# Decoder layer on one core: context products moved into slots 30 and 31, the last slots rearranged, and the last group's rows sent in one run

### Which function is being tuned?

```python
x = layernorm(x + attn(x))                    # (4, 512) tokens, 16 heads of 64, causal
# cross-attention: j_idx % n_q == i_idx leaves each query one key, so
# softmax gives 1 and the result is context @ Wv @ Wout + bout
x = layernorm(x + xattn(x, context))
logits = xf @ gate_w.T
topk_w, topk_i = jax.lax.top_k(softmax(logits), 2)
h = silu(jnp.einsum('nd,edh->neh', xf, up_w) + up_b)
ye = jnp.einsum('neh,ehd->ned', h, down_w) + down_b
y = jnp.einsum('ned,ne->nd', ye, comb) + silu(x @ sh_up_w + sh_up_b) @ sh_down_w + sh_down_b
x = layernorm(x + y)
```

### What was edited?

- The context products of the last group (`cross(G - 1, half)`) leave slot 32. The first half is issued behind slot 30, the second in the middle of slot 31, into banks 5 and 6; ScalarE copies the results into free space of the value buffer (`take_cross`, `crossed`), and VectorE adds from there.
- In slot 32's place stand the two pieces of the shared expert's first up product (`shared_up(0, ...)`), around the last `values`.
- The order of VectorE's work in slots 30 to 33 changes: no small parts between the row maxima of slot 30, attention outputs added earlier in slot 31, one `hidden_lo` in slot 33.
- The last group's logits go into bank 1, and their product waits for `silu_done` only; `rank(G - 1)` stands directly behind the first tile's up product.
- GpSimd sends group 2's rows 2 to 7 without waits between them, takes the targets of four tiles ahead of the last group's sends and of four more between them, issues those eight sends in one run, and keeps the targets eight tiles ahead of the scatters.

```diff
--- before.py
+++ after.py
@@ -55,6 +55,7 @@
 ALONE = 16
 MIDDLE = (((G - 1) * 2 * GROUP - EARLY * P) + NE * (P - 1)) // P
 PAD_AFTER = 9
+AHEAD = 4
 PIECES_AT = (8, 8, 10, 10)
 LOADS = tuple(range(0, EARLY, 4)) + tuple(range(EARLY, TILES, 4))
 XT_SPLITS = ((1, 0, 3), (1, 1, 4), (2, 0, 5), (2, 1, 6), (3, 0, 9), (3, 1, 10))
@@ -183,6 +184,7 @@
         scale_last = [[probs_t[:, t, slices(2 * c, P)] for c in range(2)] for t in range(2)]
         hid = [qkv[:, 0:2 * GROUP].rearrange("p (m n) -> p m n", m=2), probs[:, 0, :, :], probs[:, 1, :, :],
                qkv[:, 0:2 * GROUP].rearrange("p (m n) -> p m n", m=2)]
+        crossed = [vv[0][:, slices(half, 2), :] for half in range(2)]
         held = probs[:, :, :, :].rearrange("p a h n -> p (a h n)")
         marks = staged[:, 2 * GROUP:4 * GROUP]
         mark, marked = [marks[:, slices(i, EARLY * NE)].rearrange("p (t e) -> p t e", e=NE) for i in range(2)]
@@ -207,9 +209,9 @@
         pv_bank = bank[4]
         pj_bank = bank[5:7]
         fr_bank = bank[7]
-        cross_bank = [(bank[7], bank[7])] * (G - 1) + [(bank[7], bank[6])]
+        cross_bank = [(bank[7], bank[7])] * (G - 1) + [(bank[5], bank[6])]
         turn_bank = [(bank[7], bank[7])] * (G - 1) + [(bank[0], bank[1])]
-        route_bank = [bank[7]] * (G - 1) + [bank[6]]
+        route_bank = [bank[7]] * (G - 1) + [bank[1]]
         sup_bank = [bank[0:2], bank[2:4], bank[0:2]]
         sdn_bank = [bank[4:6], bank[6:8], bank[2:4], bank[5:6]]
         t_up, t_down = bank[0:2], bank[2:4]
@@ -272,6 +274,7 @@
                                                         sem("rows_ready"))
         sel_col_ready, sel_ready = sem("sel_col_ready"), sem("sel_ready")
         cross_done, cross_added = sem("cross_done"), sem("cross_added")
+        cross_taken = sem("cross_taken")
         shift2_ready, x2_half = sem("shift2_ready"), sem("x2_half")
         x2_ready, x2_tp, x2_t_ready, x2_split = sem("x2_ready"), sem("x2_tp"), sem("x2_t_ready"), sem("x2_split")
         x2_hi_ready, x2_split_last = sem("x2_hi_ready"), sem("x2_split_last")
@@ -684,35 +687,30 @@
                 send_in_slot(1, r)
                 for i in ((5, 6), (7,), (8, 9), (10, 11))[r]:
                     split_expert(i)
+            pool.wait_ge(probs_ready, 2 * (SLOTS - 3) + 1)
+            split_ctx(G - 1)
             split_expert(12)
-            split_expert(13)
             x2_lo(2)
-            split_ctx(G - 1)
-            split_expert(14)
-            split_expert(15)
+            for i in range(13, 16):
+                split_expert(i)
+            pool.wait_ge(probs_ready, 2 * (SLOTS - 1))
             send(2, 0)
-            pool.wait_ge(proj_o, 2 * UNITS - 3)
             send(2, 1)
+            pool.wait_ge(probs_ready, 2 * SLOTS)
             split_expert(16)
-            send(2, 2)
-            pool.wait_ge(pv_done, SLOTS - 1)
-            send(2, 3)
             split_expert(17)
-            send(2, 4)
-            for c in range(5, 2 * GT):
-                pool.wait_ge(up_done, 2 * (c - 4))
+            for c in range(2, 2 * GT):
                 send(2, c)
-            for i in range(XR):
+            for i in range(AHEAD):
                 target_of(i)
-            last_sends = {0: (2, 3), 1: (4, 5), 2: (6, 7)}
-            for c in range(2):
+            for c in range(2 * GT):
+                if c % 2 == 0:
+                    target_of(AHEAD + c // 2)
                 send(G - 1, c)
             for i in range(TILES):
-                if 0 < i <= TILES - XR:
-                    target_of(i + XR - 1)
+                if i + AHEAD + GT < TILES:
+                    target_of(i + AHEAD + GT)
                 send_y(i)
-                for c in last_sends.get(i, ()):
-                    send(G - 1, c)
             root_on_pool(ON_PE)
@@ -808,6 +806,8 @@
                             pe.wait_ge(o_added, s.u(2, -3))
                         elif s.p != SLOTS + 1:
                             pe.wait_ge(o_added, s.u(2, f - 1 - 4))
+                        if s.p == SLOTS - 1:
+                            pe.wait_ge(cross_taken, f - 1)
                         if f == 2:
                             pe.wait_ge(ot_ready, s.u(2, 0))
                             if s.go == 0:
@@ -883,14 +883,12 @@
                         pe.wait_ge(wvo_lo_ready, 1)
                         pe.wait_ge(rows_ready, NX + 1)
                         pe.wait_ge(sel_ready, 1)
-                    else:
+                    elif g < G - 1:
                         pe.wait_ge(place_ready, g)
-                    if g == G - 1:
-                        pe.wait_ge(count_taken, 1)
                 elif g < G - 1:
                     pe.wait_ge(cross_added, 2 * g + 1)
-                else:
-                    pe.wait_ge(o_added, 2 * UNITS - 2)
+                if g == G - 1:
+                    pe.wait_ge(o_added, 2 * UNITS - 5 + half)
                 for j in range(2):
                     o = cross_bank[g][half][:, slices(j, D)]
                     pe.matmul(o, sel[:, 0, :], rows[:, BOUT, :], start=True, stop=False)
@@ -916,7 +914,7 @@
                 pe.wait_ge(in_gate, 16)
                 pe.wait_ge(x2_t_ready, 2 * g + 2)
                 if g == G - 1:
-                    pe.wait_ge(shared_added, 4)
+                    pe.wait_ge(silu_done, 6)
                 for j in range(GT):
                     for k in range(KT):
                         mm = pe.matmul(route_bank[g][:, slices(j, NE)], x2_t[:, k, slices(j, P)], gate[:, k, :],
@@ -929,6 +927,8 @@
                     pe.wait_ge(tables_ready, 1)
                 if g < G - 1:
                     pe.wait_ge(logits_taken, g + 1)
+                else:
+                    pe.wait_ge(shared_added, 4)
                 o = fr_bank[:, 0:GT * NE]
                 here = chosen[:, slices(g, GT), :]
                 pe.matmul(o.rearrange("p (j e) -> p j e", j=GT), ones_b[:, :],
@@ -947,7 +947,7 @@
                                        start=(t == 0), stop=(t == g * GT + GT - 1))
                 mm.then_inc(rank_done, 1)
-            def shared_up(g):
+            def shared_up(g, ms=range(2)):
                 pe.wait_ge(x2_split, 2 * g + 2)
                 if g == 0:
                     pe.wait_ge(masked, 8 * SLOTS)
@@ -957,7 +957,7 @@
                     pe.wait_ge(pt_b, SLOTS)
                 elif g == 2:
                     pe.wait_ge(silu_done, 2)
-                for m in range(2):
+                for m in ms:
                     for k in range(KT):
                         c = slice(k * D + m * P, k * D + (m + 1) * P)
                         mm = three(pe, sup_bank[g][m][:, :], w_hi[:, NE, 0, c], w_lo[:, NE, 0, c],
@@ -968,7 +968,6 @@
                 half, m = divmod(n, 2)
                 if n == 0:
                     pe.wait_ge(x2_split_last, 2)
-                    pe.wait_ge(logits_taken, G)
                     pe.wait_ge(place_ready, G)
                     pe.wait_ge(count_taken, 2)
                 if n >= 2:
@@ -1023,6 +1022,8 @@
                 pe.wait_ge(xg_ready, i + 1)
                 if i < 2:
                     pe.wait_ge(silu_done, 6)
+                if i == 1:
+                    pe.wait_ge(logits_taken, G)
                 o = t_up[i % 2][:, 0:D]
                 pe.matmul(o, sel[:, 0, :], rows[:, bass.ds(e, 1), :].rearrange("p e n -> p (e n)"),
                           start=True, stop=False)
@@ -1064,9 +1065,11 @@
                 mid.setdefault(after(g, 4), []).append(lambda g=g: x2_turn(g, 1))
                 behind.setdefault(after(g, 4), []).append(lambda g=g: route(g))
                 (soon if g == G - 2 else behind).setdefault(after(g, 5) + (g == G - 2), []).append(lambda g=g: rank(g))
-            behind[SLOTS] = [lambda: cross(G - 1, 0), lambda: values(Slot(SLOTS + 1)), lambda: cross(G - 1, 1)]
+            behind.setdefault(SLOTS - 2, []).append(lambda: cross(G - 1, 0))
+            mid.setdefault(SLOTS - 1, []).append(lambda: cross(G - 1, 1))
+            behind[SLOTS] = [lambda: shared_up(0, range(1)), lambda: values(Slot(SLOTS + 1)),
+                             lambda: shared_up(0, range(1, 2))]
             all_slots(slot, behind)
-            shared_up(0)
             shared_up(1)
             shared_up(2)
             shared_down(0)
@@ -1075,7 +1078,7 @@
             x2_turn(G - 1, 1)
             pe.wait_ge(ex_split, len(STAGED))
             pe.wait_ge(lists_ready, 1)
-            filler = {0: [lambda: rank(G - 1)]}
+            filler = {}
             for n, i in enumerate(PIECES_AT):
                 filler.setdefault(i, []).append(lambda n=n: piece_up(n))
             experts = {}
@@ -1095,6 +1098,8 @@
                             skip_runtime_bounds_check_because="the list is made of compares that count to at most NE")
                         experts.update(zip(range(several.start, several.stop), numbers))
                     tile_up(i, experts[i])
+                if i == 0:
+                    rank(G - 1)
```

(55 more changed lines are left out.)

### Where does the old version spend its time?

One profiled execution on the slowest core, in us unless ns is written; L12 is line 12 of the kernel. 1 busy time (PEld: TensorE's weight loads), 2 busy tenths in 40 slices (PEclk: granted clock), 3 DMA queues, 4 the chain that ended last, 5 costly groups with the idle time before them and its releaser, 6 DMA issues.

```text
span 468.4 us, 11056 instructions
## 1 busy us (share of the span) xinstructions
PE 442.9 (95%) x3657; PEld 400.0 (85%) x3657; DVE 307.9 (66%) x1249; ACT 297.3 (63%) x920; POOL 211.5 (45%) x246
## 2 busy tenths in 40 slices
PE   8999999999999999999999999987998799999991
PEld 7889898988989889889898897976887689999980
DVE  3376675868786657696585969784975624333395
ACT  3688657686576865668668556664525477776635
POOL 1899597430205011202176355733413855666621
PEclk9999999999999999999999999978999999999996
DMA  5950121400400000020022131120012563444775
GB/s 151 308 187 0 61 91 48 136 0 1 136 2 1 1 24 24 25 69 1 0 70 80 58 114 64 28 69 25 34 58 81 157 170 108 126 122 128 252 240 180
DMA packets 26543, 40.16 MB, mean 86 GB/s; under 512 B 3199, under 2 KB 17683, under 8 KB 26483
## 3 DMA queue, kind: packets, MB, share of 16 engines
q1 hardware_dynamic: 21532, 27.86, 19.2%
q0 software_dynamic: 3408, 9.33, 5.5%
q10 hardware_dynamic: 1547, 2.27, 1.7%
HBM read 26.83 MB, written 12.61 MB: 84 GB/s over the span
## 4 chain that ended last, share of the span: by engine, by line
PE 78%; DVE 8%; issue 5%; POOL 4%; DMA 3%; ACT 2%; SPq 1%; ACTq 0%; POOLq 0%; DVEq 0%
PE bank L306 17%; PE bank L307 17%; PE bank L308 17%; PE bank L825 7%; PE bank L875 6%; PE bank L836 6%; PE bank L778 1%; POOL xg_dram L607 1%; DVE xacc L1855 1%; POOL y_dram L630 1%; PE bank L1019 1%; PE bank L1041 1%; PE bank L922 1%; DMA xacc<-in_x_t 1%; DVE probs L1465 1%
## 5 line engine op out<-in xcount | busy, mean ns | idle before, releaser
L1196 ACT ACTIVATE probs<-probs,negmax 128x128 f32<-128x128 f32 x256 | 99.7, 393 | 27.4 <-DVE negmax L1455 27.4
L1455 DVE CUSTOM_DVE_ANT_0 probs<-bank,mask 128x128 f32<-128x128 f32 x256 | 62.7, 285 | 45.1 <-PE bank L825 45.1
L306 PE MATMUL bank<-w_hi,ot_hi 128*128 (+1 forms) x284 | 81.7, 288 | 0.0
L307 PE MATMUL bank<-w_lo,ot_hi 128*128 (+1 forms) x284 | 81.3, 286 | 0.0
L308 PE MATMUL bank<-w_hi,ot_lo 128*128 (+1 forms) x284 | 81.1, 285 | 0.0
L607 POOL DMA_INDIRECT xg_dram<-xacc,place x32 | 33.0, 1030 | 67.6 <-PE bank L836 29.6
L1465 DVE TENSOR_TENSOR probs<-probs,rsum 128x512 f32<-128x512 f32 x64 | 59.9, 936 | 2.2
L306 PE MATMUL bank<-xt_hi,w_hi 128*128 128x512 f32 (+1 forms) x148 | 59.4, 401 | 0.5 <-ACT qkv L1159 0.4
L307 PE MATMUL bank<-xt_lo,w_hi 128*128 128x512 f32 (+1 forms) x148 | 57.6, 389 | 0.0
L308 PE MATMUL bank<-xt_hi,w_lo 128*128 128x512 f32 (+1 forms) x148 | 57.5, 389 | 0.0
L1208 ACT ACTIVATE ot_hi<-bank,cols 128x512 fp32r<-128x512 f32 x32 | 22.0, 686 | 52.4 <-PE bank L875 52.4
(11 more groups left out here) (235 smaller groups left out, 1062.3 us busy)
## 6 DMA issues: line engine op xcount, KB each, us to landing
qkv<-xg_dram SPq DMA_DIRECT2D x39, 128.5 KB, 2.1
ex_raw<-in_w_experts SPq DMA_DIRECT2D x18, 256.0 KB, 2.5
w_raw<-in_w_quads SPq DMA_DIRECT2D x10, 256.0 KB, 4.7
xacc<-in_x SPq DMA_DIRECT2D x4, 512.0 KB, 4.4
ex_raw<-in_w_cross SPq DMA_DIRECT2D x4, 512.0 KB, 3.9
w_raw<-in_ctx_t_in ACTq DMA_DIRECT2D x4, 512.0 KB, 4.0
w_raw<-in_w_quads SPq DMA_DIRECT2D x3, 512.0 KB, 7.3
xacc<-in_x_t SPq DMA_DIRECT2D x3, 512.0 KB, 6.9
```

The source lines that it names most:

```text
L306: pe.matmul(o, a_hi, b_hi, start=first, stop=False)
L307: pe.matmul(o, a_hi, b_lo, start=False, stop=False)
L1196: nc.scalar.activation(tile, tile, ACT.Exp, scale=-1.0, bias=negmax[:, s.par, h, j:j + 1], accum_out=sums[:, s.par, h, j:j + 1]).then_inc( ...
L1455: nc.vector.tensor_tensor_reduce(probs[:, s.par, h, slices(j, P)], sc_bank[h][:, slices(j, P)], mask[:, :], -SCALE, 3.0e38, ALU.add, ALU.m ...
```

### How fast was the old version?

| | |
|---|---|
| Median of 3 executions | 469.71 us (468.34 to 470.27) |
| Profiled execution, its own time | 470.2 us |
| Its span in the profile | 468.4 us |
| Granted TensorE clock, mean | 0.978 |
| PE busy | 442.9 us (95%) |
| DVE busy | 307.9 us (66%) |
| ACT busy | 297.3 us (63%) |
| POOL busy | 211.5 us (45%) |

### What was expected?

TensorE was taken to bound the kernel (busy 442.9 of 468.4 us), so only its idle time and low clock could return. Terms 5.5 + 2.5 + 0.5 = 8.5 us gave 461.5 us, between 456.5 and 466.5.

### Did it help?

Run time went down by 1.3%.

The changed kernel takes 463.44 us (462.58 to 465.8, 4 runs) against 469.99 us of the kernel before (4 runs): ratio 0.9873, 95% interval 0.9827 to 0.9919, that is 6.5 us or 1.4% faster. The profiled execution took 463.2 us, span 461.5 us.

The account below looks back on a forecast made before the run.

Parts of the forecast that it names:

- the attention part: Slots 30 to 32 up to the turn: what they give back, less 1.5 us lost at the turn, leaves 5.5 us.
- the tiles: Tile stage: targets taken eight tiles ahead return 2.5 us, ranking earlier adds half a microsecond.
- Targets ahead: Tile stage: targets taken eight tiles ahead should return 2.5 us of TensorE's 4.5 us wait for gathered rows.
- earlier ranking: Ranking earlier adds half a microsecond of gain.
- The stores behind eight sends: Scatters behind eight sends hold back eight output buffers; with a shared-stage clock loss, 473 us; chance of slower 0.04.
- Slots 30 to 32: TensorE between 304 and 326 us: 3.5 us of idle and 3.5 us of low clock come back.
- 1.5 us lost again at the turn: Last group's turn: twelve shared products (2.8 us) precede the last projections, VectorE's chain loses only 1.3 us; 1.5 us less gain.

### Why was the prediction right, and where its sizes were off?

Forecast were 461.5 us, 8.5 us less; measured were 463.4 us, 6.5 us less. The main cause of the gain is that GpSimd now reads the tiles' targets (the rows to which a tile's results go) earlier. A tile's buffer is free for the next load only then, so the loads of gathered rows no longer wait for it. With only the targets moved ahead the kernel before fell from 467.7 to 463.3 us (ratio 0.9890), with GpSimd's whole new order from 470.8 to 464.0 us (0.9876), against 0.9873 for the full change. With all else changed and GpSimd's old order kept it took 470.5 us against 470.8 (0.9955).

The forecast had the parts the other way round: 5.5 of its 8.5 us were to come from the attention part and 3.0 from the tiles. In the traces the turn (TensorE's first transposes of the last group's rows) came 2.9 us earlier, and the way from there to tile 17 got 5.6 us shorter. That the total came so near is in part luck: the two errors, 2.6 us each, cancel, and what is still missing was lost behind tile 17 (1.6 us in the traces).

- **Targets ahead return 2.5 us of the 4.5 us of waits, and earlier ranking half a microsecond.** The mechanism was right and the term too small. The load queue's 15.3 us of waits for targets went to none, TensorE's 4.5 us for gathered rows too, and from tile 0 to tile 17 it took 40.69 us instead of 45.66. TensorE's idle time there fell from 4.8 to 0.65 us, so that nearly all of the waits came back and not half. The half microsecond for ranking was not tried by itself.
- **The stores behind eight sends could cost more than is won.** The run of sends does cost, but by another way: with the sends in one run and the targets left four ahead the kernel took 474.8 us, 1.4% slower, because the fifth target came behind the sends (8.1 us of wait for one tile). In neither trace does an engine wait for an output buffer. The change avoids the loss by taking four targets ahead of the sends and four between them.
- **Slots 30 to 32 return 3.5 us of idle and 3.5 us of low clock.** This is the step that failed. From 304 to 326 us the low clock was worth 3.3 us less (mean clock 0.77 to 0.92 over 22 us: 5.1 to 1.8 us), but idle only 1.0 us (5.0 to 4.0). Of the clock's 3.3 us a part may be chance: with these slots as they were, three other kernels had 0.84 there in their profiled executions, 3.5 us lost instead of 5.1. The prediction counted the waits that vanish and not what the engine waited for next. VectorE is busy 18.75 of these 22 us, 14.41 before; TensorE ran ahead of it and met a new wait of 2.8 us for slot 31's attention remainder. That wait was partly made by the change itself, which put the remainder behind the first row maxima in slot 31: back in front, the wait was 0.7 us and the kernel took 461.0 us (ratio 0.9801). It was partly GpSimd: with three of its weight splits cut to 8 of 512 columns a VectorE multiply beside them took 0.69 instead of 1.56 us and a cast 0.17 instead of 1.18 us, the wait was 0.8 us, and the kernel took 460.3 us (0.9807). In the trace of the changed kernel both VectorE instructions begin after a subtraction on GpSimd and end after it. The Trainium skill, SBUF — State Buffer, section "Who interferes with whom", says that a VectorE instruction with two SBUF inputs contends with a GpSimd instruction that reads SBUF, that a cast can contend too when it runs in a two-port mode, and that the shared ports are an exclusive lock. By that rule, the trace agrees for the multiply; whether the cast ran in such a mode no run here shows.
- **1.5 us lost again at the turn.** A wait appeared where it was expected, 2.2 us long, but the reason given, shared products ahead of the last projections, does not hold in the trace: even with them there TensorE waits 0.7 us for the remainder that those projections need, so they fill a hole. What bounds the turn is VectorE's chain from the last attention addition (328.10 us) to the normalisation (ending at 341.09 us). The last projections start 2.1 us earlier than before (324.95 for 327.09 us), and from the end of the last addition to the normalisation VectorE takes 11.4 us instead of 12.2, where the forecast had 1.3 us less: together the 2.9 us of the turn, not 5.5. No run moved these products, so this is a reading and not a test.
- **The attention part's worth is not settled.** This part, tried only as a whole and together with group 2's sends without waits and the earlier ranking, gained 2.1 us by the ratio without the new order of targets (0.9912 to 0.9998, its two longest executions left out) and 0.3 us by the medians of all executions; on top of it nothing that the intervals resolve. In the traces it brings the turn forward by 1.3 us against the kernel that has GpSimd's new order alone (341.52 to 342.84 us), and then loses 1.7 us of low clock in the first tiles. Its stretch from the last tile to the end is 1.3 us longer (26.53 to 25.21 us), with 1.2 us of waits of TensorE for rows read back, where the kernel before has none. That stretch took 25.2 to 27.0 us in the eight traces, and 26.1 us in the kernel before with only the targets ahead, so it need not be the attention part's. Why it is longer was not tried.

### What carries over to other kernels?

When an in-order engine does both long jobs and the tiny job that frees a buffer, look at the queue that waits for the buffer: here a 0.3 us instruction behind 1 us sends and stores held loads for 15.3 us and cost some 1% of the kernel (467.7 to 463.3 us with that alone mended), and grouping the long jobs without moving the tiny ones first made it worse by 1.4%. When a wait is to be filled with other work, ask which engine is full in that stretch; its next result is where the saved time stops, and the order on that engine is worth as much as the filling. Take away one half of a reordering at a time, because two halves can have opposite signs.

### What did the runs show of the hardware?

A wait of TensorE can cost more than its length, by an amount that one execution does not foretell. A 2.2 us wait at the turn was followed by 1.7 us of loss at 1.2 GHz in the profiled execution of the changed kernel (in 350 to 356 us, 9 us after the gap and behind another 1.05 us of idle in 348 to 350 us), and by 5.2 us in that with GpSimd's old order, where the clock stayed at 0.50 to 0.51 from 342 to 354 us. In slot 31 it was the other way round: behind 2.8 us of waiting the changed kernel worked at 1.2 GHz for some 4 us (1.8 us lost), and behind 2.6 us the kernel with GpSimd's old order lost nothing (clock 1.00 from 304 to 330 us). The same slots 30 to 33, untouched, lost 5.25 us of low clock before the turn in the profile of the kernel before and 3.5 us in the three profiled kernels that left them as they were. In ten executions the kernel with GpSimd's old order and the rest changed ranged from 465.5 to 473.4 us. The Trainium skill, TensorE: Matmul & The Clock Gate, section "What's actually happening", says that the gate's window runs freely, so that the moment of the change depends on where in it the work lands, and gives half a microsecond either way for it. No run here shows the window itself, nor whether it accounts for a spread as large as this one.

A VectorE instruction that began during a GpSimd subtraction of 128x512 values ended only after it: a multiply took 1.56 us instead of 0.69, and a cast of only 128x8 values 1.18 us instead of 0.17. Issuing a send or a store of 128 rows kept GpSimd busy for 0.97 us each in the trace of the kernel with the sends in one run, with 0.30 us to the next.
